# Eight heads per score run, in a two-layer decoder on one core

### Which function is being tuned?

```python
x = x + self_attention(layernorm(x))              # layer 0, 16 heads of 8
x = x + cross_attention(layernorm(x), context)    # layer 0, 16 heads of 8
x = x + experts(layernorm(x))                     # layer 0
x = x + self_attention(layernorm(x))              # layer 1, other code, untouched
x = x + cross_attention(layernorm(x), context, mask)   # layer 1, 16 heads of 8
x = x + experts(layernorm(x))                     # layer 1

def attention(x, kv):                             # per batch and head
    q, k, v = x @ Wq.T + bq, kv @ Wk.T + bk, kv @ Wv.T + bv
    p = softmax(q @ k.T / sqrt(8))
    return concat(p @ v) @ Wo.T + bo
```

### What does the change do?

A step now has two score runs of eight heads. Each run fills both banks of `ps_max` and both banks of `ps_exp`; one maximum over 128 x 1024 elements and one exponent over 128 x 1024 elements empty them, where there were two of 128 x 512 each. The next run waits for both. The products with the values of the first run of a batch move to the end of the batch's own step, and those of the second run stand behind the first run of the next step. The other products are divided between the two gaps that lie between runs. The query and key projections, which followed each other in odd steps, are now one in an even step (q) and one in an odd step (k). The transpose of the attention's output, its bias and the statistics of the next norm come a step later. On the transfer queue the reads into `QK` stand ahead of the step's small transfers of the maxima.

```diff
...
             follow.sp_start(sp)
 
             def emit(t):
+                if t.has(-2 * LA, 2 * NG_ALL - 1 - 2 * LA):
+
...
                if t.has(1 - MA, NB_ALL - MA):
...
-
-                    p, half = slot(t, LA), t.k % 2
-                    if half == 0:
-                        if opening is not None and t.k == -2 * LA:
...
 
-            def maxima(t, u):
+            def maxima(t, v):
 
                 if t.has(-MA, NB_ALL - MA - 1):
-                    dve.wait_ge(max_scored, t.batch(UNITS, MA * UNITS + u + 1))
-                    if u == 0:
+                    dve.wait_ge(max_scored, t.batch(PAIRS, MA * PAIRS + v + 1))
+                    if v == 0:
                         need(dve, shiftT_made, t.batch(1, MA - 1))
-                    half, heads = heads_of(u)
-                    nc.vector.tensor_reduce(neg_max[(t.k + MA) % 2][:, half, heads.start:heads.stop], ps_max[:, u % 2, :].rearrange("q (h k) -> q h k", h=HU),
+                    nc.vector.tensor_reduce(neg_max[(t.k + MA) % 2][:, :, heads_of(v)], ps_max[:].rearrange("q a (h k) -> q a h k", h=HU),
                                             AX.X, ALU.max, negate=True).then_inc(max_taken, 1)
 
...
                 maxima(t, 0)
+                if t.has(3, NB_ALL + 2):
+
+                    dve.wait_ge(x_done, t.batch(1, -2))
+                    apart(dve, t, turns_dve)
+                    norm.take_stats(nc, x_sb, (t.k - 3) % norm.SLOTS, t.batch(1, -3 - layer_at(t, -3) * B)).then_inc(stats_taken, 1)
+                if odd and t.has(-2 * FA - 1, 2 * NG_ALL - 2 * FA - 3):
+                    normalise(t)
+                if not odd and t.has(4, NB_ALL + 2):
+                    dve.wait_ge(stats_taken, t.batch(1, -2))
+                    apart(dve, t, turns_dve)
+                    dve.wait_ge(rstd_ready, t.group(1, -1))
+                    apart(dve, t, turns_dve)
+                    for j in range(G):
+                        last = norm.aggregate(nc, (t.k - 4 + j) % norm.SLOTS)
+                    last.then_inc(moments_ready, 1)
                 maxima(t, 1)
-                if t.has(2, NB_ALL + 1):
-
-                    dve.wait_ge(y_made, t.batch(1, -1))
-                    dve.wait_ge(x_biased, t.group(1, 0))
-                    xb = row(x_sb, t.batch(1, -2 - layer_at(t, -2) * B))
-                    nc.vector.tensor_tensor(xb, ps_out[:, 1, :], xb, ALU.add).then_inc(x_done, 1)
-                maxima(t, 2)
+                if t.has(-MA, NB_ALL - MA - 1):
+
+                    dve.wait_ge(max_taken, t.batch(PAIRS, (MA + 1) * PAIRS))
+                    low, high = (shift_of(t, MA)[:, :, :, i] for i in range(SHIFT))
+                    nc.vector.tensor_tensor(low, neg_max[(t.k + MA) % 2][:], high, ALU.subtract).then_inc(shift_ready, 1)
                 if t.has(1, NB_ALL):
 
                     dve.wait_ge(spread_turned, t.batch(1, 0))
...
                     dve.wait_ge(recip_ready, t.batch(1, 0))
                     need(dve, oT_made, t.batch(1, -1))
                     nc.vector.tensor_tensor(o_tok[:], o_spread[:, :, 0:HD], recip[:].unsqueeze(2).to_broadcast([S, H, HD]), ALU.mult).then_inc(o_ready, 1)
-                maxima(t, 3)
-                if t.has(-MA, NB_ALL - MA - 1):
-
-                    dve.wait_ge(max_taken, t.batch(UNITS, (MA + 1) * UNITS))
-                    low, high = (shift_of(t, MA)[:, :, :, i] for i in range(SHIFT))
-                    nc.vector.tensor_tensor(low, neg_max[(t.k + MA) % 2][:], high, ALU.subtract).then_inc(shift_ready, 1)
                 if t.has(2, NB_ALL + 1):
-                    dve.wait_ge(x_done, t.batch(1, -1))
-                    apart(dve, t, turns_dve)
-                    norm.take_stats(nc, x_sb, (t.k - 2) % norm.SLOTS, t.batch(1, -2 - layer_at(t, -2) * B)).then_inc(stats_taken, 1)
-                if odd and t.has(-2 * FA - 1, 2 * NG_ALL - 2 * FA - 3):
-                    normalise(t)
+
+                    dve.wait_ge(y_made, t.batch(1, -1))
+                    dve.wait_ge(x_biased, t.group(1, 0))
+                    xb = row(x_sb, t.batch(1, -2 - layer_at(t, -2) * B))
+                    nc.vector.tensor_tensor(xb, ps_out[:, 1, :], xb, ALU.add).then_inc(x_done, 1)
                 if opening is not None and t.reg is None and t.k in OPEN_DVE:
                     opening.take_stats(nc, dve, OPEN_DVE[t.k])
                 if opening is not None and t.reg is None and t.k == FIRST + 4:
                     opening.fold_table(nc, dve)
-                if odd and t.has(3, NB_ALL + 1):
-                    dve.wait_ge(stats_taken, t.batch(1, -1))
-                    apart(dve, t, turns_dve)
-                    dve.wait_ge(rstd_ready, t.group(1, 0))
-                    apart(dve, t, turns_dve)
-                    for j in range(G):
-                        last = norm.aggregate(nc, (t.k - 3 + j) % norm.SLOTS)
-                    last.then_inc(moments_ready, 1)
                 if t.reg is None:
                     for j in FRONTS.get(t.k, ()):
                         follow.dve_front(dve, Turn(None, j))
...
 
-            def exp_unit(t, u):
-                act.wait_ge(exp_scored, t.batch(UNITS, u + 1))
-                need(act, pv_done, t.batch(UNITS, -UNITS + u + 1))
-                half, heads = heads_of(u ^ 1)
-                nc.scalar.activation(E[:, half, heads.start:heads.stop, :], ps_exp[:, u % 2, :].rearrange("k (h q) -> k h q", h=HU), ACT.Exp,
+            def exponents(t, v):
+                act.wait_ge(exp_scored, t.batch(PAIRS, v + 1))
+                need(act, pv_done, t.batch(PAIRS, -PAIRS + v + 1))
+                nc.scalar.activation(E[:, :, heads_of(v), :], ps_exp[:].rearrange("k a (h q) -> k a h q", h=HU), ACT.Exp,
                                      scale=scale).then_inc(exp_done, 1)
 
             def emit(t):
...
-            def scores(t, u):
+            def scores(t, v):
 
                 with_max, with_exp = t.has(-MA, NB_ALL - MA - 1), t.has(0, NB_ALL - 1)
                 q_of, e_of = (t.k + MA) // G % RING, slot(t)
                 max_of, exp_of = (slice(j * S, (j + 1) * S) for j in ((t.k + MA) % G, t.k % G))
                 if with_max:
-                    if u == 0:
+                    if v == 0:
                         pe.wait_ge(qk_placed[q_of], t.turn(96, 1, MA))
-                    need(pe, max_taken, t.batch(UNITS, MA * UNITS + u - 1))
+                    need(pe, max_taken, t.batch(PAIRS, MA * PAIRS + v))
                 if with_exp:
-                    if u == 0:
+                    if v == 0:
                         pe.wait_ge(shift_placed[t.k % 2], t.group(32, 32))
-                    need(pe, exp_done, t.batch(UNITS, u - 1))
-                for r in range(2):
-                    here, there = slice(r * BASE, (r + 1) * BASE), slice((1 - r) * BASE, (2 - r) * BASE)
-                    if masked and with_max:
-                        nc.tensor.matmul(ps_max[here, u % 2, :].rearrange("q (h k) -> q h k", h=HU), identb[here, here],
-                                         drop_q[here].unsqueeze(1).to_broadcast([BASE, HU, S]), start=True, stop=False, skip_group_check=True)
-                    if masked and with_exp:
-                        nc.tensor.matmul(ps_exp[there, u % 2, :].rearrange("k (h q) -> k h q", h=HU), identb[here, here],
-                                         drop_k[here].unsqueeze(1).to_broadcast([BASE, HU, S]), start=True, stop=False, skip_group_check=True)
-                max_half, max_heads = heads_of(u)
-                exp_half, exp_heads = heads_of(u ^ 1)
-                for i in range(HU):
-                    if with_max:
-                        rows, h = rows_of(max_half, ROWS), max_heads[i]
-                        last_max = nc.tensor.matmul(ps_max[:, u % 2, i * S:(i + 1) * S], QK[q_of][rows, 0, h, max_of], QK[q_of][rows, 1, h, max_of],
-                                                    start=not masked, stop=True, skip_group_check=masked)
-                    if with_exp:
-                        rows, h = rows_of(exp_half, ROWS + SHIFT), exp_heads[i]
-                        last_exp = nc.tensor.matmul(ps_exp[:, u % 2, i * S:(i + 1) * S], QK[e_of][rows, 1, h, exp_of], QK[e_of][rows, 0, h, exp_of],
-                                                    start=not masked, stop=True, skip_group_check=masked)
+                    need(pe, exp_done, t.batch(PAIRS, v))
+                for half in range(HALVES):
+                    for r in range(2):
+                        here, there = slice(r * BASE, (r + 1) * BASE), slice((1 - r) * BASE, (2 - r) * BASE)
+                        if masked and with_max:
+                            nc.tensor.matmul(ps_max[here, half, :].rearrange("q (h k) -> q h k", h=HU), identb[here, here],
+                                             drop_q[here].unsqueeze(1).to_broadcast([BASE, HU, S]), start=True, stop=False, skip_group_check=True)
+                        if masked and with_exp:
```

(164 more changed lines are left out.)

4 lines of the change are left out of this document (2 added, 2 removed).

### What does the profiler show before the change?

The page is one execution under the profiler, slowest core; times in us unless marked ns, Lnnn a source line. Parts: engine busy times, 40 slices in busy tenths (PEclk is TensorE's granted clock), DMA queues, the critical chain, the costliest instruction groups (busy, mean ns, idle before and its releaser), DMA issues.

```text
span 1130.3 us, 33735 instructions
## 1 busy us (share of the span) xinstructions
PE 978.8 (87%) x10494; PEld 700.2 (62%) x10494; DVE 827.5 (73%) x2302; ACT 691.6 (61%) x1801; POOL 649.6 (57%) x1020
## 2 busy tenths in 40 slices
PE   3699999999988727399999888888999999878997
PEld 2466666666656616377767667766566655656886
DVE  5588887888887716288878688877777777747675
ACT  1277787777787402155556688775566666645775
POOL 8767787877784565500068577418766861423443
PEclk9999998999999767699999999999999999978999
DMA  5875687976783011012233111205655561045450
GB/s 144 173 154 128 126 152 160 183 157 137 145 210 101 27 54 41 37 48 77 77 100 106 45 33 28 56 1 110 142 115 125 114 139 32 2 172 182 177 195 28
DMA packets 81458, 119.67 MB, mean 106 GB/s; under 512 B 16720, under 2 KB 62704, under 8 KB 80288
## 3 DMA queue, kind: packets, MB, share of 16 engines
q1 hardware_dynamic: 66704, 85.24, 31.8%
q0 software_dynamic: 9472, 27.27, 8.2%
q10 hardware_dynamic: 5136, 5.31, 2.5%
HBM read 80.75 MB, written 36.18 MB: 103 GB/s over the span
## 4 chain that ended last, share of the span: by engine, by line
PE 56%; DVE 13%; issue 8%; DMA 8%; POOL 6%; another core or an unknown queue 4%; ACT 3%; SPq 2%; DVEq 0%; POOLq 0%; ACTq 0%
DMA QK<-heads_qk_parts 6%; PE heads_ps_pv L992 4%; PE heads_ps_max L970 3%; PE experts_ps_gu L2488 3%; PE cross_ps_max L960 3%; PE cross_ps_pv L992 3%; PE cross_ps_max L970 3%; PE experts_ps_gu L2490 2%; PE experts_ps_gu L2489 2%; PE experts_ps_y L2509 2%; DVE heads_neg_max L772 2%; PE experts_ps_y L2510 2%; PE experts_ps_hT L2496 1%; PE experts_ps_gate L1892 1%
## 5 line engine op out<-in xcount | busy, mean ns | idle before, releaser
L772 DVE TENSOR_REDUCE heads_neg_max<-heads_ps_max 128x4 f32<-128x512 f32 x256 | 171.8, 682 | 45.6 <-PE heads_ps_max L970 43.2
L844 ACT ACTIVATE heads_E<-heads_ps_exp 128x512 f32<-128x512 f32 x256 | 150.0, 602 | 26.9 <-PE heads_ps_pv L992 22.3
L2182 POOL DMA_INDIRECT experts_gathered<-experts_y_dram,experts_index x64 | 62.3, 973 | 116.2 <-DMA experts_y_dram<-experts_y_sb 95.8
L2404 ACT ACTIVATE experts_act_out<-experts_ps_gu 128x256 f32<-128x256 f32 x110 | 42.4, 386 | 124.9 <-PE experts_ps_gu L2490 78.8
L970 PE MATMUL heads_ps_max<-QK 48*128 48x128 bf16 x1024 | 103.1, 226 | 15.4 <-DMA QK<-heads_qk_parts 11.8
L772 DVE TENSOR_REDUCE cross_neg_max<-cross_ps_max 128x4 f32<-128x512 f32 x128 | 86.7, 684 | 36.8 <-PE cross_ps_max L970 36.3
L2509 PE MATMUL experts_ps_y<-experts_down,experts_hT_hi 128*128 (+1 forms) x220 | 70.2, 339 | 49.4 <-DVE experts_hT_lo L2308 43.6
L974 PE MATMUL heads_ps_exp<-QK 50*128 50x128 bf16 x1024 | 103.3, 223 | 0.0
L970 PEld LDWEIGHTS heads_ps_max<-QK 48*128 48x128 bf16 x1024 | 59.1, 97 | 60.9 <-issue 24.2
L844 ACT ACTIVATE cross_E<-cross_ps_exp 128x512 f32<-128x512 f32 x128 | 76.5, 599 | 31.7 <-PE cross_ps_exp L974 16.2
L2303 DVE TENSOR_TENSOR experts_hidden<-experts_act_out,experts_ps_gu 128x256 f32<-128x256 f32 x110 | 46.2, 420 | 55.5 <-ACT experts_act_out L2404 42.9
(11 more groups left out here) (323 smaller groups left out, 3168.8 us busy)
## 6 DMA issues: line engine op xcount, KB each, us to landing
experts_share<-experts_cT_dram SPq DMA_DIRECT2D x7, 2304.0 KB
heads_qk_parts<-heads_parts POOLq DMA_DIRECT2D x32, 384.0 KB, 4.6
QK<-heads_qk_parts SPq DMA_DIRECT2D x64, 192.0 KB
QK<-heads_qk_parts SPq DMA_DIRECT2D x64, 128.0 KB
cross_qk_parts<-cross_parts POOLq DMA_DIRECT2D x16, 384.0 KB, 4.4
QK<-cross_qk_parts SPq DMA_DIRECT2D x32, 192.0 KB
experts_xs_dram<-load_stats SPq DMA_DIRECT2D x26, 192.0 KB, 2.9
experts_xs<-experts_xs_dram SPq DMA_DIRECT2D x78, 64.0 KB
```

The costliest lines, as they stand in the source:

```text
L772: nc.vector.tensor_reduce(neg_max[(t.k + MA) % 2][:, half, heads.start:heads.stop], ps_max[:, u % 2, :].rearrange("q (h k) -> q h k", h=HU ...
L844: nc.scalar.activation(E[:, half, heads.start:heads.stop, :], ps_exp[:, u % 2, :].rearrange("k (h q) -> k h q", h=HU), ACT.Exp, scale=scal ...
L2182: pool.indirect_dma_start(gathered[n % GATHERS][:], None, y_dram[h], bass.IndirectOffsetOnAxis(index[:, choice, b:b + 1], 0)).then_inc(loa ...
```

### How fast was the old version?

| | before |
|---|---|
| median of 3 runs | 1146.16 us (1137.57 to 1150.68) |
| the profiled execution's own time | 1132.39 us |
| its span | 1130.3 us |
| PE, busy | 978.8 us (87%) |
| DVE, busy | 827.5 us (73%) |
| ACT, busy | 691.6 us (61%) |
| POOL, busy | 649.6 us (57%) |
| chain that ended last, by engine | PE 56%, DVE 13%, issue 8%, DMA 8%, POOL 6% |
| first entry of that chain by line | DMA QK<-heads_qk_parts 6% |

### What happened to the run time?

Slower: a run takes 7.7% more time than it did.

| | before | after |
|---|---|---|
| median of 10 runs | 1145.29 us (1129.91 to 1152.02) | 1227.85 us (1221.97 to 1235.51) |
| ratio | | 1.0767, 95% interval 1.0718 to 1.0817 |
| the profiled execution's own time | 1132.39 us | 1219.37 us |
| its span | 1130.3 us | 1217.3 us |

A forecast was written before the change was run, and what follows sets the result against it. The prediction took TensorE as the busiest engine, so only waiting could be gained: 19 us less in layer 0, 1 us less in the masked layer, about 1 us cost at the ends; 1127 us, range 1098 to 1158.

The forecast's parts named there:

- No bank is spare: Score banks: with none spare, the second run waits for a whole maximum; some 0.2 us allowed in even steps, nothing in odd.
- some 0.2 us of waiting in even steps: Between the runs of an even step: products last about as long as the 1.21 us maximum, leaving some 0.2 us wait.
- The gain of 0.3 us per step in layer 0: Layer 0: a step goes from 4.88 to about 4.58 us, 64 x 0.3 = 19 us less.
- whatever is gained has to be waiting: Both stretches: TensorE is the busiest engine and its products stay as many, so any gain must come from waiting.
- The larger maximum: VectorE: a maximum of 1024 columns takes about 1.21 us, an estimate; two such save about 0.3 us per step.
- The waits for QK and the slow pace behind them: TensorE: a QK read takes 6.10 us, products after it 1.01 us instead of 0.57; most of these waits should go.
- The masked layer: Masked layer, 32 steps of 5.43 us: VectorE waits 36.3 us for TensorE's scores, so TensorE limits it; 1 us less.
- The rival that was named: All 96 steps: TensorE stalls behind VectorE's maximum, some 0.4 us net each, about 1170 us; slower by over 1% given 0.15.

### Why was the prediction wrong?

About 1.6% faster was forecast, and the kernel became 7.7% slower: 1227.9 us where it took 1145.3. The main cause of these 82.6 us is a wait that the prediction did not list. The change moves the products with the values of a batch's first run to the end of that batch's own step. They overwrite the one PSUM bank (`ps_pv`, memory that TensorE writes and VectorE reads) that still holds the output of the batch before, and VectorE divides that output only behind its maximum of the second run, 1.22 us long. TensorE works its list in order, so it stands there: 112.8 us idle in front of these products in 96 steps, 0.2 us before the change. With the bank freed early by a copy on ScalarE the kernel took 1152.7 us instead of 1227.9; with the division moved ahead of that maximum, and nothing else, 1165.6 us; with the products put back into the next step 1162.0 us. Beside these three the kernel before took 1145.0 us.

The failed step is the list of what the change adds. "No bank is spare" was said of the score banks alone, with some 0.2 us of waiting in even steps; for the output bank, where a writer had been moved ahead of a reader, the sum had no term. The wait there measured 112.8/96 = 1.2 us per step. The diff shows it in two places: before, the first products of a step waited for a division that VectorE had made in the step before; now they wait for one of the same step, and on VectorE that division stands behind the second maximum.

The gain of 0.3 us per step in layer 0 failed as well, apart from this wait. From 4.88 us a step was to go to about 4.58; with the large wait removed, or most of it, in one of the three ways above it took 4.94 us (copy), 5.03 us (division moved ahead) and 4.99 us (products put back).

Point by point:

- TensorE is the busiest engine and its products stay as many, so "whatever is gained has to be waiting". Its busy time fell all the same, from 978.8 to 939.1 us, and the scores for the maxima in layer 0 were busy for 83.5 us where they had been for 103.1, as the rows below show. It stays near 82 us in each variant with runs of eight heads, and is 104.8 us where the four-head units stay. Why a longer run counts as less busy time was not looked into, and in no run did it shorten the steps: with the copy TensorE is busy for 938.2 us, and the steps are no shorter than before.
- The larger maximum, estimated at 1.21 us, took 1.224 us, so a step of layer 0 saves 4 x 0.681 - 2 x 1.224 = 0.28 us of VectorE, where about 0.3 was forecast. The size was right, in part by luck, as the 420 ns for 256 columns came from another operation, a product of two tiles. That time was no gain, as VectorE's time counts here only through what TensorE waits for.
- About 0.2 us of waiting in even steps for a whole maximum: in layer 0 TensorE waited 11.0 us for it, 35 times, 0.3 us each. The mechanism was right and the term about right as long as the large wait stood. With the copy it was 14.5 us, 47 times, and 12.2 us for whole exponents came beside it, for which the sum had no term.
- The waits for QK and the slow pace behind them were to go. The waits were 11.8 us in all, 0.18 us for each of the 64 steps. The pace had little to give: TensorE's mean granted clock over the steps of layer 0 was 0.98 before, and 0.97 after the change. With only the earlier reads put into the kernel before, the wait for QK fell from 11.8 to 2.3 us, a wait of 13.5 us for the small transfers came in its place, and the time was 1152.9 us, a ratio of 1.008 (1.003 to 1.013). This step failed too: the order of a queue was changed, and only the transfers that were moved ahead were looked at, not those that now leave later.
- The masked layer was to change little, 1 us less. It lost the same 0.75 us per step as layer 0 (5.43 to 6.18 us), by the same wait: 34.0 of the 112.8 us. With the copy it took 5.39 us a step, which is that 1 us.
- The rival that was named, stalls behind the maximum of about 0.4 us in each step and 1170 us, had the right pair of engines and the wrong bank. TensorE's idle time grew from 151.5 to 278.2 us, 112.6 us of it at the overlooked bank, and its busy time fell by 39.7 us; together that is the 87 us between the two spans.

The scores for the maxima of layer 0 on TensorE, before and after:

```profile
L970 PE MATMUL heads_ps_max<-QK 48*128 48x128 bf16 x1024 | 103.1, 226 | 15.4 <-DMA QK<-heads_qk_parts 11.8
...
L972 PE MATMUL heads_ps_max<-QK 48*128 48x128 bf16 x1024 | 83.5, 228 | 21.3 <-DVE heads_neg_max L776 11.0
```

With the copy the kernel is still 0.6 to 1.8% slower than before, but in its steps hardly anything of that is found. In the profiled executions its steps take 489.0 us in all and those of the kernel before 486.3, while 22.3 us lie between the spans. In the steps other waits took the place of the gain: in layer 0 TensorE waits 14.5 us for whole maxima, 12.2 us for whole exponents and 13.0 us for the small transfers; they were not taken away one by one.

Open is the stretch from the last maximum of layer 0 to the first of the masked layer, which the change hardly touches. It took 438.9 us in the profile before, at a mean granted TensorE clock of 0.91, and 452.8 to 460.6 us in the five others, at 0.88 to 0.90; 452.8 us is the kernel in which only the order of the transfers differs. The profiled execution of the kernel before, 1132.4 us, is also among the fastest of that kernel, which ranges from 1130 to 1158 us. So single profiles do not settle whether the change lengthens this stretch.

### What carries over to other kernels?

When a product is moved ahead in the order of an engine, list for each bank that it writes who reads its last contents, and where that reader stands in its own engine's order; a reader that stands behind a long operation holds up the engine that was to be kept busy. Merging two operations into one saves a fixed cost, and what is queued behind it then waits for the whole of the longer one: 1.22 us here, where it was 0.68. Of a wait on several semaphores, take the operation whose end fits the start, and check in the source that it is waited for: here the page named a copy and "issue", and it was a division.

### What did the runs show of the hardware that was not expected?

With its input in SBUF instead of PSUM, the division of the attention's output was at times over six times as long. In the kernel after, from PSUM, it took 290 to 293 ns in layer 0. In the variant with the copy, both inputs in SBUF, the median is about the same and the longest 2271 ns (min/median/max ns, after and with the copy):

```profile
L811 DVE TENSOR_TENSOR heads_o_tok<-heads_ps_pv,heads_recip x64: 290/292/293, 62.4 to 415.1; 128x128 f32<-128x128 f32 x64
...
L813 DVE TENSOR_TENSOR heads_o_tok<-heads_o_copy,heads_recip x64: 291/294/2271, 64.3 to 371.3; 128x128 f32<-128x128 f32 x64
```

The 64 divisions of layer 0 kept VectorE busy for 38.2 us, where they had for 18.7. TensorE's weight loads waited 11.8 us for these divisions, so the 1152.7 us of that variant may hold a cost of the copy's own. One of the long ones on the timeline of that variant, with GpSimd's work beside it (start us, us):

```profile
202.48 0.74 POOL L713 TENSOR_TENSOR x_sb<-x_sb,heads_bo 128x256 f32<-128x256 f32 x1
202.66 1.94 DVE L813 TENSOR_TENSOR heads_o_tok<-heads_o_copy,heads_recip 128x128 f32<-128x128 f32 x1
...
203.16 1.28 POOL L249 TENSOR_TENSOR experts_gate_up_lo<-experts_whole,experts_gate_up_hi 128x512 fp32r<-128x512 f32 x1
```

It ends 0.16 us after the second of these GpSimd instructions, which ends at 204.44. The Trainium skill (SBUF — State Buffer, "Who interferes with whom") states that a VectorE instruction with two SBUF inputs contends with a GpSimd instruction that reads SBUF. The same page of the Trainium skill ("SBUF: two separate sides") states that the one that starts first holds the ports that the two share for its whole instruction, and that the other is blocked. The trace agrees: 1.94 us here, against 0.29 us with one input in PSUM.

The output bank uses only 256 of its 512 columns, and the other half looks like a free second buffer. The Trainium skill (PSUM — Partial Sum Buffer, "PSUM bank collisions raise a hardware error") says that two engines must not be on one bank in the same 32-partition quadrant at once, whichever columns they touch. No run here shows it; a second buffer in that half was not tried.
